# A graph layer and a mixture of experts: fills on SyncE, VectorE's small steps in another order, the next aggregate ahead of the transposes

**Profiler page.** How to read it: one execution, slowest core, us unless ns; L and a number is a source line. 1 busy time by engine, 2 the same in 40 slices (tenths; PEclk the granted TensorE clock), 3 DMA queues, 4 the chain that set the end, 5 groups by cost and what they waited for, 6 DMA issues and landing times.

```text
span 609.1 us, 15623 instructions
## 1 busy us (share of the span) xinstructions
PE 505.0 (83%) x3810; PEld 467.5 (77%) x3810; DVE 514.0 (84%) x2176; ACT 332.1 (55%) x812; POOL 331.7 (54%) x375
## 2 busy tenths in 40 slices
PE   1858888888888884108999999999999999999992
PEld 0647666677666673008999999999999999999992
DVE  5599889989998888606988999989889989998982
ACT  4757476777775652004555555555555555555550
POOL 3024142755767777473555555555555565555554
PEclk9988799999997886557999999999999999999997
DMA  7944833444311111596776777787777787777720
GB/s 225 238 122 135 265 105 91 147 121 134 115 42 49 56 51 54 147 256 187 222 224 198 221 212 218 240 235 234 218 214 238 222 235 221 210 213 231 202 81 1
DMA packets 92200, 104.00 MB, mean 171 GB/s; under 512 B 14035, under 2 KB 63469, under 8 KB 92112
## 3 DMA queue, kind: packets, MB, share of 16 engines
q1 hardware_dynamic: 79168, 80.27, 46.4%
q0 software_dynamic: 11216, 21.44, 10.7%
q10 hardware_dynamic: 1728, 1.29, 0.9%
HBM read 79.90 MB, written 26.56 MB: 175 GB/s over the span
## 4 chain that ended last, share of the span: by engine, by line
DVE 64%; issue 14%; PE 9%; DVEq 4%; DMA 2%; POOL 2%; ACT 2%; POOLq 1%; ACTq 0%; SPq 0%
DVE xn L1102 8%; DVE with_low L1110 8%; DVE plus_low L1130 8%; DVE with_both L1115 7%; DVE xt_lo L1094 5%; DVE pre L775 5%; PE ps_h L1175 4%; DVE st L792 3%; DVE st L712 2%; DVE result L1135 2%; DVEq L1115 2%; DVE pay_early L783 2%; ACT xn L583 1%; POOL scratch L551 1%; DVEq L1110 1%
## 5 line engine op out<-in xcount | busy, mean ns | idle before, releaser
L566 POOL DMA_INDIRECT out<-result,out_at x182 | 183.3, 1007 | 142.4 <-DVE result L1135 112.2
L1271 PE MATMUL ps_y<-w_all,gel 128*128 x1456 | 177.0, 275 | 0.0
L1271 PEld LDWEIGHTS ps_y<-w_all,gel 128*128 128x128 f32 x1456 | 170.0, 192 | 0.0
L682 ACT ACTIVATE gel<-ps_hid,w_s 128x256 f32<-128x256 f32 x364 | 143.0, 475 | 32.4 <-PE ps_hid L1262 31.4
L551 POOL DMA_INDIRECT scratch<-pay_early,rows_at x80 | 82.0, 1025 | 105.7 <-issue 54.9
L675 ACT ACTIVATE xt_hi<-ps_xt 128x256 fp32r<-128x256 f32 x91 | 35.0, 385 | 139.7 <-PE ps_xt L1248 136.2
L1260 PE MATMUL ps_hid<-xt_hi,w_s 128*128 128x256 f32 x364 | 110.6, 304 | 0.0
L1261 PE MATMUL ps_hid<-xt_lo,w_s 128*128 128x256 f32 x364 | 102.9, 283 | 0.0
L1262 PE MATMUL ps_hid<-xt_hi,w_s 128*128 128x256 f32 x364 | 102.7, 282 | 0.0
L1115 DVE SCALAR_TENSOR_TENSOR with_both<-b_rows,pay_c,with_low 128x128 f32<-128x128 f32 x182 | 56.0, 349 | 25.9 <-DVE with_low L1110 25.9
L1175 PE MATMUL ps_h<-w_c,xt 128*128 128x256 f32 x256 | 71.8, 431 | 0.0
(11 more groups left out here) (169 smaller groups left out, 716.6 us busy)
## 6 DMA issues: line engine op xcount, KB each, us to landing
w_s<-w_dram SPq DMA_DIRECT2D x182, 257.0 KB
pay_c<-scratch SPq DMA_DIRECT2D x91, 133.0 KB
xs<-in_x SPq DMA_DIRECT2D x32, 256.0 KB, 3.5
adjs<-in_adj SPq DMA_DIRECT2D x32, 256.0 KB, 3.9
out<-result,out_at POOLq DMA_INDIRECT x182
scratch<-zeros POOLq DMA_DIRECT2D x16, 133.0 KB, 4.8
w_dram<-w_block POOLq DMA_DIRECT2D x1, 2056.0 KB, 9.3
scratch<-pay_early,rows_at POOLq DMA_INDIRECT x80
```

What stands on the lines that cost most here:

```text
L566: pool.indirect_dma_start(out_rows, bass.IndirectOffsetOnAxis(out_at[:, t % OUT_RING, s:s + 1], 0), result[:, t % OUT_RING, s], None, boun ...
L682: last = nc.scalar.activation(gel[:, t % 2, HC * i + c], ps_hid[:, t % 2, i, c], ACT.Gelu, bias=bias[:, c:c + 1])
L1271: last = nc.tensor.matmul(ps_y[t % 2][:, s, i], gel[:, t % 2, HC * i + c, s * P:s * P + P], w2_all[:, c, bass.ds(e * P, P)], start=c == 0, ...
```

**Timings so far.**

| | before |
|---|---|
| median of three runs | 610.99 us (609.18 to 612.07) |
| the profiled execution's own time | 610.77 us |
| its span | 609.1 us |
| busy in the span: TensorE, VectorE, ScalarE, GpSimd | 83%, 84%, 55%, 54% |
| VectorE busy in the 40 us from 100 us (first stage) | 37.43 us |
| TensorE busy in the 61 us from 309 us (second stage) | 60.95 us |
| GpSimd scatters run back to back | from 177.47 to 252.28 us, then from 258.18 to 266.82 us |
| DMA at 260 to 280 us | 254 GB/s, 0.89 of the queues' time |
| DMA at 309 to 370 us | 208 GB/s, 0.73 of the queues' time |

**Task.**

```python
# graph layer, on the normalised x
h = LN(x) @ W_msg
msg = (adj^T @ h) / max(deg, 1)            # 0 where deg is 0
x = x + relu(LN(x) @ W_upd + msg + bias)
# mixture of experts, on the normalised new x: 16384 tokens, 8 experts, top 2
probs = softmax(LN(x) @ gate_w + gate_b)
x = x + sum over the top two e of probs[e] * (gelu(LN(x) @ W1[e] + b1[e]) @ W2[e] + b2[e])
```

**Modification.** All fills go to SyncE: four before the plan, four more after the first four loads of rows, and then one with each tile of the second stage, four tiles ahead of the tile that needs it. The second group of the first norm is split in two. In the first stage VectorE's small steps that need one another are put apart, with steps of other chains between them; some routing steps move ahead of the messages, and steps 6 of the two norms change places with others. TensorE issues the aggregate of tile k + 1 ahead of the transposes of x2 of tile k. At the very beginning tile 0's projection and its copies move one or two steps.

```diff
-NORM_GROUPS = [1, 3] + 7 * [4]
+NORM_GROUPS = [1, 1, 2] + 7 * [4]
...
-SP_FILLS = 4
-ACT_FILLS = 12
+FILL_AHEAD = 4
...
+            def fill(p):
+                if p < NP:
+                    at = sp.value_load(fill_row[0:1, p:p + 1], min_val=0, max_val=NP * REGION - SLOTS)
+                    sp.dma_start(scratch[bass.ds(at, SLOTS)].rearrange("(q s) c -> q (s c)", s=SUB), zeros[:])\
+                      .then_inc(filled[p], 16)
             sp.wait_ge(fill_ready, 1)
...
-            for p in range(SP_FILLS):
-                fill(sp, at[p], p)
+            for p in range(FILL_AHEAD):
+                fill(p)
...
             for t in range(W1_RING):
                 load_rows(t)
+            for t in range(W1_RING):
+                fill(t + FILL_AHEAD)
             for t in range(W1_RING, PTILES):
                 read_plan(t)
                 load_rows(t)
                 load_w1(t)
+                fill(t + FILL_AHEAD)
...
# GpSimd, ahead of the second stage's scatters
-            pool.wait_ge(fill_ready, 1)
-            for first_p in range(ACT_FILLS, NP, 8):
...
-                for i in range(8):
-                    fill(pool, at[i], first_p + i)
...
# ScalarE
+                if k == -1:
+                    keep_h(0, 0)
+                    keep_h(0, 1)
...
-                if inside(k + 1):
+                if inside(k + 1) and k >= 0:
                     keep_h(k + 1, 0)
                     keep_h(k + 1, 1)
...
                 if k == -STATS_AHEAD:
                     normalise(0)
+                if k == 1 - STATS_AHEAD:
                     keep_xt1(0)
...
-            for p in range(SP_FILLS, ACT_FILLS):
-                fill(act, at[p - SP_FILLS], p)
...
# VectorE, the order of a tile in the first stage
+                def routes_early(count):
+                    if second_dev is None:
+                        routes(count)
                 degrees(k, 1)
+                row_statistics(early, 0)
+                degrees(k, 2)
+                row_statistics(early, 1)
+                degrees(k, 3)
                 first_norm(norm_dev, 6)
-                degrees(k, 2)
-                first_norm(norm_dev, 7)
-                degrees(k, 3)
-                row_statistics(early, 0)
+                second_norm(second_dev, 6)
+                routes_early(1)
                 if inside(k):
                     mean_messages(k)
-                first_norm(norm_dev, 8)
-                row_statistics(early, 1)
+                first_norm(norm_dev, 7)
+                second_norm(second_dev, 7)
+                routes_early(1)
                 if inside(k):
                     graph_output(k)
+                first_norm(norm_dev, 8)
+                second_norm(second_dev, 8)
+                row_statistics(early, 2)
                 first_norm(norm_dev, 9)
-                second_norm(second_dev, 6)
-                row_statistics(early, 2)
+                second_norm(second_dev, 9)
+                routes_early(1)
+                output_statistics(k, 0)
                 first_norm(norm_dev, 10)
...
# TensorE
             for k in range(-STATS_AHEAD, TILES + 1):
+                if k == -1:
+                    project(0)
                 if inside(k + 2):
                     turn_xn1(k + 2)
-                if inside(k + 1):
+                if inside(k + 1) and k >= 0:
                     project(k + 1)
-                if inside(k):
-                    turn_x2(k)
                 if inside(k + 1):
                     aggregate(k + 1)
                 if inside(k):
+                    turn_x2(k)
                     gate(k)
```

More of the change, by code:

```diff
@@ L391, in goes_on_for @@
             return goes_on[:, at:at + NP * (G * n + 1)]
-        def fill(engine, at, p):
-            engine.dma_start(scratch[bass.ds(at, SLOTS)].rearrange("(q s) c -> q (s c)", s=SUB), zeros[:])\
-                  .then_inc(filled[p], 16)
         @block.sync
@@ L434, in _ @@
                 load_adj(k)
+            def fill(p):
[3 more added lines that the diff above has]
+                      .then_inc(filled[p], 16)
             sp.wait_ge(fill_ready, 1)
-            _, at = nc.values_load_multi_w_load_instructions(
-                fill_row[0:1, 0:SP_FILLS], engines=[mybir.EngineType.SP], min_val=0, max_val=NP * REGION - SLOTS)
-            for p in range(SP_FILLS):
-                fill(sp, at[p], p)
+            for p in range(FILL_AHEAD):
+                fill(p)
             planned = {}
@@ L553, in _ @@
                             .then_inc(scattered, 16)
-            pool.wait_ge(fill_ready, 1)
-            for first_p in range(ACT_FILLS, NP, 8):
-                _, at = nc.values_load_multi_w_load_instructions(
-                    fill_row[0:1, first_p:first_p + 8], engines=[mybir.EngineType.Pool],
-                    min_val=0, max_val=NP * REGION - SLOTS)
-                for i in range(8):
-                    fill(pool, at[i], first_p + i)
             for t in range(PTILES):
@@ L991, in _ @@
-                row_statistics(late, 3)
+                routes(1)
                 output_statistics(k, 1)
                 routes(1)
+                row_statistics(early, 3)
+                routes(1)
+                for g in range(G):
+                    row_statistics(late, g)
+                output_statistics(k, 2)
+                routes(1)
                 first_norm(norm, 1)
-                routes(1)
                 first_norm(norm, 2)
                 first_norm(norm, 3)
-                routes(1)
@@ L999, in _ @@
-                output_statistics(k, 2)
+                output_statistics(k, 3)
                 routes(1)
                 first_norm(norm, 4)
[L1002 to L1005, removed]
                 second_norm(second, 1)
@@ L1008, in _ @@
                 second_norm(second, 3)
+                first_norm(norm, 5)
                 second_norm(second, 4)
@@ L1011, in _ @@
                 second_norm(second, 5)
-                if k == 1 - STATS_AHEAD:
+                if k == 2 - STATS_AHEAD:
                     centre_weights()
```

**Effect.** New time over old: 1.067, so slower.

The changed kernel takes 656.71 us (median of four; 649.88 to 666.82) where the kernel before took 611.45 us. Two of the changed kernel's five executions, the profiled one (666.82 us) among them, ran slower at a lower mean TensorE clock (0.893 and 0.905, the others 0.922 to 0.935); without them its median is 652.43 us, 41 us more than before, or 1.067 times as long, 95% interval 1.062 to 1.073. The forecast was 601 us.

A forecast was written before the change was run, and what follows sets the result against it. It took VectorE, then GpSimd's scatters from 177.5 us, to bound the first stage and TensorE the second. The turn's 5 us and the first stage's 5 us gave 611 - 5 - 5 = 601 us, range 588 to 609.

The forecast's parts named there:

- The aggregate ahead of the transposes: First stage, TensorE's order: forecast to win little, since VectorE seldom waits for the aggregate; no size given.
- 91 tiles should keep their pace: Second stage: TensorE's and its order there unchanged, so its tiles were forecast to run as fast as before.
- The strongest way to no gain: Second stage: 24 moved fills, 3.2 MB or some 13 us of queues, delay rows and weights; VectorE's waits eat its gain: 614 us.
- The turn between the stages: From first to second stage: four fills instead of twelve, rows started about 3.8 us earlier and landing sooner, 5 us won.
- The stop of GpSimd's scatters: End of first stage: scatters stand still 5.89 us while twelve fills are sent; with four, most of it was to go.
- an estimate for rows that land sooner: At the turn: without GpSimd's sixteen fills in the queues, rows should land about 1.5 us sooner.
- VectorE's steps: First stage: separated steps, net about 0.8 us in four tiles up to tile 20; 5 us with the shorter first groups.
- The waits for guesses: First stage: second norm's steps 6, now before the messages, wait for ScalarE's barely ready guess, 1.27 us once in four tiles.

**Why the prediction was wrong.**

The kernel became 41 us slower, from 611.45 to 652.43 us by the executions that can be compared, where 10 us faster was forecast. The main cause is TensorE's new order in the first stage: alone it took the kernel from 611.6 to 635.5 us, and with it put back the changed kernel took 623.9 us. The second cause is the move of the fills to SyncE: alone 627.7 us. VectorE's new order alone gave 608.3 us.

- "The aggregate ahead of the transposes wins little, since VectorE seldom waits for it." This is the step that failed most. It asked only what the order gives VectorE, not what it takes from ScalarE. TensorE runs its matmuls in program order. With the transposes of x2 (the graph layer's new x) ahead of the aggregate, they can run while ScalarE still copies h, the projection by W_msg, and ScalarE goes straight on to copy them. With the aggregate first, the transposes stand behind a matmul that needs that very copy of h, so ScalarE idles for the aggregate and the transposes, 1.70 us in a tile. Its next norm comes later by that, and with it TensorE's next projections and the next copy of h: a ring, in which a tile takes 6.90 us, where a group of four before took 24.5 us, 6.1 a tile. In 180 us of the first stage (60 to 240 us) ScalarE waited for those transposes 18.4 us before, and 44.9 us with the new order alone. The Trainium skill, PSUM — Partial Sum Buffer, Engine vs sequencer instructions, says that the queues of ScalarE and VectorE are strictly first in, first out and that matmuls start in program order; the trace agrees: in each tile shown the transposes start behind the aggregate (152.83 behind 151.86 us), though ScalarE stood idle for them.
- In such a ring TensorE's clock counts too. With the new order alone the granted clock was 1.00 from 139 to 160 us, TensorE being busy 15.80 of these 21 us, and a tile took 6.90 us. From 160.4 to 170 us the granted clock was 0.64, so part of that time at the lower of its two levels, 1.2 and 2.4 GHz, and a tile took 9.50 us, its projections 3.13 us instead of 1.89. Three tiles of that trace were so long, about 8.7 us together above 6.90 each. The kernel before has such a tile as well (8.2 us, at 0.79), so how much of the 24 us is the clock's was not separated; the step from 6.1 to 6.9 us a tile needs no lower clock.
- The second stage's "91 tiles should keep their pace". They didn't: 359 to 360 us from the first load of rows in every profile with the fills on SyncE, 338.9 before. The strongest way to no gain named the fills, but priced them by bytes. They cost by SyncE's instructions: a fill's read of an address and its issue bring a tile's work from 3.3 to 4.35 us, above TensorE's 3.43. Two idle reads for each of 20 tiles, with no transfer, cost as much (629.6 us). The Trainium skill, Trainium Kernel Development and Optimization, Key Constraints, says that issuing DMAs from several engines saves only the sequencer's issue time; here the issuing engine's time, its reads of addresses with it, was the whole matter.
- The turn between the stages was to win 5 us: from the last routing to the first load of rows it won about 3 us in the changed kernel and 1.1 to 3.4 us in the other profiles with fills on SyncE. The stop of GpSimd's scatters was taken for the work of twelve fills; with four it was still 3.5 to 4.75 us (5.89 before). What holds it wasn't found. Of the 5 us, 1.5 were an estimate for rows that land sooner without GpSimd's fills; no run shows that by itself.
- VectorE's steps were to win 5 us net of waits. Alone they won 3 us (0.994, interval 0.992 to 0.997); the direction was right. The waits for guesses were priced at 1.27 us once in four tiles, and alone they were 11.9 us in all (4.6 before). The three parts alone add to 24 + 16 - 3 = 37 us; the 4 us to the 41 measured are within the intervals of these times, so no interplay of the parts is shown.

**What to carry to other kernels.**

Before moving an instruction ahead in an in-order engine, ask of the instruction that it passes who waits for that, and what the moved one itself waits for: if it is the same engine, the move can close a ring. Price work given to a queue's engine by the engine's period from tile to tile, reads of registers and all, against the pace of the bottleneck; bytes and the queue's busy time don't show it. Time the parts of a mixed change one at a time: here one helped by 3 us under two that cost 40.

**What the runs showed of the hardware.**

One bounds-checked read of a value into a register of SyncE takes 0.5 to 0.55 us of its time (3.24 to 3.34 us a tile without and 4.35 us with two of them), and the timeline of its queue shows none of it. The records of the line itself do: a TENSOR_LOAD of 0.27 us, register work of 0.15 us and an assertion of 0.02 us (medians of 40). The Trainium skill, DMA: Bandwidth & Descriptors, Latency and other measured facts, gives about 600 ns as the floor of a `tensor_load`; the loads of one value here took less than half of that, and the measurement decides. The scatters' stop between the stages became shorter with fewer fills sent just before it, but not in proportion: 5.9 to 6.8 us with twelve, 3.5 to 4.75 us with four.
